# Joined head products, epsilon on POOL, weight differences in quarters, and new orders of the engines in an attention and expert kernel

**Profiler page.** How to read it: one execution, slowest core, us unless ns; L and a number is a source line. 1 busy time by engine, 2 the same in 40 slices (tenths; PEclk the granted TensorE clock), 3 DMA queues, 4 the chain that set the end, 5 groups by cost and what they waited for, 6 DMA issues and landing times.

```text
span 634.0 us, 12250 instructions
## 1 busy us (share of the span) xinstructions
PE 508.0 (80%) x3882; PEld 376.9 (59%) x3897; DVE 419.5 (66%) x883; ACT 347.7 (55%) x653; POOL 253.1 (40%) x237
## 2 busy tenths in 40 slices
PE   3673798899899878601388999998999999999980
PEld 2452555666666644501266777776887777877750
DVE  6445448888888765589268888785655656646551
ACT  1210568678677577200178878775656565655530
POOL 4000634344333334100322665445555456544334
PEclk9985689898898799655799999999999999999996
DMA  4368676766756541140134776645323233332323
GB/s 160 123 167 186 183 201 173 213 161 189 210 149 179 151 151 43 42 141 0 43 89 149 173 166 158 156 105 125 60 54 56 46 66 52 59 51 44 34 24 43
DMA packets 57563, 72.55 MB, mean 114 GB/s; under 512 B 18649, under 2 KB 42841, under 8 KB 57369
## 3 DMA queue, kind: packets, MB, share of 16 engines
q1 hardware_dynamic: 45984, 56.03, 31.1%
q0 software_dynamic: 11520, 15.74, 14.9%
HBM read 49.08 MB, written 22.41 MB: 113 GB/s over the span
## 4 chain that ended last, share of the span: by engine, by line
PE 54%; DVE 17%; ACT 8%; issue 5%; DMA 4%; POOL 1%; SPq 0%; ACTq 0%; POOLq 0%; DVEq 0%
PE bank L1257 19%; PE bank L1273 10%; PE bank L1124 4%; PE bank L1110 4%; PE bank L1133 3%; PE bank L1147 3%; PE bank L1078 3%; DMA out<-FB,slot_tok 2%; DVE FB L1021 2%; DVE WE L877 2%; DVE FB L1017 2%; PE bank L1092 2%; PE bank L1228 2%; PE bank L1140 2%; PE bank L1284 1%
## 5 line engine op out<-in xcount | busy, mean ns | idle before, releaser
L1257 PE MATMUL bank<-FB,WE 128*128 128x0 bf16 x1440 | 188.5, 281 | 1.3 <-ACT FB L723 1.2
L1257 PEld LDWEIGHTS bank<-FB,WE 128*128 x1440 | 137.0, 98 | 30.7 <-issue 2.0
L1017 DVE TENSOR_TENSOR FB<-FB,bank 128x512 f32<-128x512 f32 x120 | 82.5, 687 | 105.2 <-ACT FB L730 100.4
L591 POOL DMA_INDIRECT out<-FB,slot_tok x60 | 95.7, 1595 | 103.6 <-DVE FB L1029 95.1
L730 ACT ACTIVATE FB<-bank 128x512 f32<-128x512 f32 x120 | 71.7, 598 | 102.3 <-PE bank L1257 91.3
L1273 PE MATMUL bank<-FB,WE 128*128 128x0 bf16 x720 | 104.1, 280 | 13.3 <-DVE FB L1021 10.3
L582 POOL DMA_INDIRECT FB<-x_parts,slot_tok x60 | 63.9, 1066 | 100.0 <-PE bank L1228 48.2
L1273 PEld LDWEIGHTS bank<-FB,WE 128*128 x720 | 63.8, 97 | 42.1 <-issue 27.2
L1021 DVE TENSOR_TENSOR FB<-FB 128x512 bf16<-128x512 f32 x120 | 82.4, 687 | 0.0
L525 POOL TENSOR_TENSOR WE<-FB,WE 128x1024 bf16<-128x1024 f32 x26 | 55.5, 2138 | 58.5 <-ACT WE L622 58.5
L736 ACT ACTIVATE FB<-FB 128x512 bf16<-128x512 f32 x120 | 74.9, 624 | 0.2 <-DVE FB L1017 0.2
(11 more groups left out here) (173 smaller groups left out, 660.2 us busy)
## 6 DMA issues: line engine op xcount, KB each, us to landing
FB<-w SPq DMA_DIRECT2D x26, 512.0 KB, 5.8
WE<-w SPq DMA_DIRECT2D x44, 256.0 KB
WE<-q_parts SPq DMA_DIRECT2D x32, 200.0 KB
WE<-x SPq DMA_DIRECT2D x16, 256.0 KB, 4.9
q_parts<-FB SPq DMA_DIRECT2D x32, 128.0 KB
x_parts<-WE SPq DMA_DIRECT2D x20, 128.0 KB, 4.2
out<-WE SPq DMA_DIRECT2D x20, 128.0 KB, 4.5
q_parts<-WE SPq DMA_DIRECT2D x16, 128.0 KB
```

Source lines behind the costliest of these rows:

```text
L591: pool.indirect_dma_start(out=out, out_offset=bass.IndirectOffsetOnAxis(ap=slot_tok[:, c:c + 1].bitcast(U32), axis=0), in_=y_sb[c % 2], in ...
L1017: nc.vector.tensor_tensor(hid[k % 2], hid[k % 2], up_bank[k % 2][1][:, :], ALU.mult).then_inc(h_ready, 1)
L1257: ins = nc.tensor.matmul(to, wf[:, bass.ds(at + o, P)], xgT[s % 2][:, 2 * part + kc, :].shape_from_register(long[s % 2]), start=(z == 0), ...
```

**Starting point.**

| what | before |
|---|---|
| time, median of 3 executions | 634.52 us (633.24 to 636.4) |
| profiled execution: its time / its span | 635.76 us / 634.0 us |
| TensorE matmul (PE) busy over the span | 508.0 us, 80% |
| VectorE (DVE) busy | 419.5 us, 66% |
| ScalarE (ACT) busy | 347.7 us, 55% |
| POOL busy | 253.1 us, 40% |
| granted TensorE clock, mean | 0.905 of full speed |

**Task.**

```python
q1, q2 = heads(layernorm(x) @ q1_w.T), heads(layernorm(x) @ q2_w.T)
k1, v1, k2 = heads(ctx @ kv1_w.T)[0], heads(ctx @ kv1_w.T)[1], heads(ctx @ kv2_w.T)[0]
attn1 = softmax(q1 @ k1.T * SCALE); attn2 = softmax(q2 @ k2.T * SCALE)
o = (attn1 - (lambda_1 - lambda_2 + 0.1) * attn2) @ v1          # heads joined: 256 wide
o = o * rsqrt(mean(o * o) + 1e-6) * norm_w
x = x + o @ proj_w.T + proj_b
h = layernorm(x)
w, idx = top_k(softmax(h @ gate_w.T), 2); w = w / sum(w)
g, u = split(h @ gate_up_proj[e].T, 2)
x = x + sum over the two experts e of w[e] * (silu(g) * u) @ down_proj[e].T
```

**Change tried.** The products of the heads with the reciprocal sums are made for both branches in one VectorE instruction, over two banks, and so are the two reciprocals. Epsilon is added on POOL, in front of the power. A weight difference of 1024 columns becomes four of 256. The negation covers both tiles at once. All five plans are new. In the set-up the small tensors and the first two weight pieces are loaded earlier; the third row group of the key stack, and the queries of batch 1, go out behind the loads of batch 0's stacks, for which the upper key part is read twice from its one copy; the inputs of batch 2 are turned in the set-up, and batch 0's maxima in the plans. Core of the diff:

```diff
@@ -104,12 +104,13 @@
-        o_sb = big(TPB * D).rearrange("p (t n) -> p t n", t=TPB)
+        o_ab = big(TPB * 2 * D).rearrange("p (t a n) -> p t a n", t=TPB, a=2)
+        o_sb = o_ab[:, :, 0, :]
@@ -184,7 +184,8 @@
-        bank = [ctx.enter_context(nc.psum_tensor(f"bank{i}", [P, 512], F32)) for i in range(8)]
+        banks = ctx.enter_context(nc.psum_tensor("bank", [P, 8, 512], F32))
+        bank = [banks[:, i, :] for i in range(8)]
@@ -298,28 +301,29 @@
-            ("S", 1, 0), ("Q", 1, 2), ("SC", 2, 1), ("S", 2, 0), ("SC", 3, 1), ("S", 3, 0), ("OT", 0, -1), ("S", 4, 0), ("LG", 0, -2), ("SC", 4, 1),
-            ("S", 5, 0), ("SC", 5, 1), ("S", 6, 0), ("X2", 1, -2), ("SC", 6, 1), ("S", 7, 0), ("SC", 7, 1), ("DT", 1, -1), ("PV", 0, 0), ("S", 8, 0),
-            ("SC", 8, 1), ("S", 9, 0), ("SC", 9, 1), ("PJ", 0, -1), ("S", 10, 0), ("S", 11, 0), ("PV", 1, 0), ("S", 12, 0), ("OT", 1, -1),
-            ("XT", 0, 3), ("SC", 10, 1), ("SC", 11, 1), ("S", 13, 0), ("PV", 2, 0), ("S", 14, 0), ("PJ", 1, -1), ("MT", 0, 1), ("S", 15, 0),
-            ("LG", 1, -2), ("Q", 0, 3), ("SC", 0, 2), ("PV", 3, 0), ("X2", 0, -1), ("SC", 1, 2), ("S", 0, 1), ("DT", 0, 0))
+            ("DT", 0, -1), ("S", 2, 0), ("SC", 2, 1), ("S", 3, 0), ("X2", 0, -2), ("SC", 3, 1), ("S", 4, 0), ("S", 5, 0), ("PV", 0, 0),
+            ("OT", 0, -1), ("S", 6, 0), ("S", 7, 0), ("SC", 4, 1), ("SC", 5, 1), ("DT", 1, -1), ("PJ", 0, -1), ("SC", 6, 1), ("S", 8, 0),
+            ("S", 9, 0), ("SC", 7, 1), ("PV", 1, 0), ("XT", 0, 3), ("LG", 0, -2), ("SC", 8, 1), ("SC", 9, 1), ("X2", 1, -2), ("S", 10, 0),
+            ("S", 11, 0), ("SC", 10, 1), ("Q", 0, 3), ("SC", 11, 1), ("OT", 1, -1), ("S", 12, 0), ("PV", 2, 0), ("S", 13, 0), ("PJ", 1, -1),
+            ("MT", 0, 1), ("S", 14, 0), ("S", 15, 0), ("LG", 1, -2), ("Q", 1, 3), ("PV", 3, 0), ("SC", 0, 2), ("S", 0, 1), ("S", 1, 1), ("SC", 1, 2))
...
-            ("OC", 0, -1), ("E", 3, 0), ("XH", 1, -2), ("E", 4, 0), ("SQ", 0, -1), ("E", 5, 0), ("C2", 1, -2), ("H", 1, 0), ("E", 6, 0), ("E", 7, 0),
-            ("E", 8, 0), ("E", 9, 0), ("OS", 0, 0), ("SQ", 1, -1), ("E", 10, 0), ("E", 11, 0), ("OS", 1, 0), ("E", 12, 0), ("OC", 1, -1),
-            ("H", 2, 0), ("E", 13, 0), ("XC", 0, 3), ("E", 14, 0), ("MC", 0, 1), ("OS", 2, 0), ("E", 15, 0), ("QH", 0, 3), ("OS", 3, 0),
-            ("C2", 0, -1), ("XH", 0, -1), ("H", 0, 1), ("E", 0, 1), ("E", 1, 1), ("QH", 1, 3), ("E", 2, 1))
+            ("E", 1, 0), ("E", 2, 0), ("E", 3, 0), ("C2", 0, -2), ("XH", 0, -2), ("E", 4, 0), ("E", 5, 0), ("OC", 0, -1), ("E", 6, 0), ("E", 7, 0),
+            ("SQ", 0, -1), ("OS", 0, 0), ("H", 2, 0), ("E", 8, 0), ("E", 9, 0), ("OS", 1, 0), ("XC", 0, 3), ("H", 0, 1), ("XH", 1, -2), ("E", 10, 0),
+            ("E", 11, 0), ("SQ", 1, -1), ("C2", 1, -2), ("QH", 0, 3), ("OC", 1, -1), ("E", 12, 0), ("E", 13, 0), ("OS", 2, 0), ("MC", 0, 1),
+            ("E", 14, 0), ("E", 15, 0), ("H", 1, 1), ("QH", 1, 3), ("OS", 3, 0), ("E", 0, 1))
...
-            ("QL", 0, 2), ("LC", 1, -3), ("MX", 0, 1), ("MX", 1, 1), ("N2", 1, -2), ("DV", 0, -1), ("MX", 2, 1), ("MX", 3, 1), ("XL", 0, -2),
-            ("QL", 1, 2), ("LC", 0, -2), ("MX", 4, 1), ("MX", 5, 1), ("LN", 0, 3), ("MX", 6, 1), ("MX", 7, 1), ("DV", 1, -1), ("MX", 8, 1),
-            ("P1", 0, -1), ("MX", 9, 1), ("P2", 0, -1), ("MX", 10, 1), ("MX", 11, 1), ("NEG", 0, 1), ("XL", 1, -2), ("P1", 1, -1), ("LS", 0, 4),
-            ("N2", 0, -1), ("P2", 1, -1))
+            ("QL", 1, 2), ("MX", 0, 1), ("MX", 1, 1), ("DV", 0, -1), ("MX", 2, 1), ("MX", 3, 1), ("N2", 1, -2), ("LN", 0, 3), ("MX", 4, 1),
+            ("MX", 5, 1), ("DV", 1, -1), ("MX", 6, 1), ("MX", 7, 1), ("P1", 0, -1), ("LC", 0, -2), ("MX", 8, 1), ("MX", 9, 1), ("MX", 10, 1),
+            ("P2", 0, -1), ("MX", 11, 1), ("NEG", 0, 1), ("QL", 0, 3), ("XL", 0, -2), ("XL", 1, -2), ("P1", 1, -1), ("N2", 0, -1), ("P2", 1, -1),
+            ("LC", 1, -2), ("LS", 0, 4))
...
-            ("R2", 0, -2), ("L", 2, -1), ("RS", 0, 3), ("R2", 1, -2), ("L", 0, 0), ("RS", 1, 3), ("RM", 0, -1), ("L", 1, 0), ("RM", 1, -1))
+            ("L", 9, -1), ("L", 10, -1), ("L", 11, -1), ("L", 0, 0), ("RM", 1, -2), ("L", 1, 0), ("L", 2, 0), ("R2", 0, -2), ("R2", 1, -2),
+            ("L", 3, 0), ("RS", 0, 3), ("L", 4, 0), ("L", 5, 0), ("L", 6, 0), ("L", 7, 0), ("RS", 1, 3), ("RM", 0, -1), ("L", 8, 0))
...
-            ("W", 1, 0), ("OX", 1, -3), ("OO", 0, -2), ("QOH", 0, 2), ("OO", 1, -2), ("QOL", 0, 2), ("QOH", 1, 2), ("XD", 0, -1), ("QOL", 1, 2),
-            ("W", 2, 0), ("XA", 0, 4), ("QI", 0, 2), ("W", 0, 1), ("OX", 0, -2), ("SH", 0, 1), ("QI", 1, 2))
-        FIRST = {"XT": 2, "XC": 2, "Q": 2, "QH": 2, "QL": 2, "QOH": 2, "QOL": 2, "QI": 2, "LS": 3, "RS": 3, "LN": 3, "XA": 4,
-                 "SC": 1, "MX": 1, "NEG": 1, "MT": 1, "MC": 1, "SH": 1}
+            ("QI", 1, 1), ("OX", 0, -3), ("OX", 1, -3), ("W", 2, 0), ("QOH", 0, 2), ("OO", 0, -2), ("XD", 0, -1), ("QOL", 0, 2), ("W", 0, 1),
+            ("OO", 1, -2), ("QOH", 1, 2), ("QOL", 1, 2), ("XA", 0, 4), ("W", 1, 1), ("QI", 0, 2), ("SH", 0, 1))
+        FIRST = {"XT": 3, "XC": 3, "Q": 2, "QH": 2, "QL": 2, "QOH": 2, "QOL": 2, "QI": 2, "LS": 3, "RS": 3, "LN": 3, "XA": 4, "SC": 1,
+                 "MX": 1, "W": 0}
@@ -376,15 +380,22 @@
+            for k in range(KC):
+                sp.dma_start(pj_sb[:, k, :], projT[k * P:(k + 1) * P, :]).then_inc(smalls_in, 16)
+                sp.dma_start(gate_sb[:, k, :], gateT[k * P:(k + 1) * P, :]).then_inc(smalls_in, 16)
+                sp.dma_start(normw[:, k:k + 1], norm_w[k * P:(k + 1) * P, :]).then_inc(smalls_in, 16)
...
+            sp.dma_start(bias_bc, proj_b.partition_broadcast(P)).then_inc(smalls_in, 16)
+            sp.dma_start(lams[:, 0, :], lam1.partition_broadcast(P)).then_inc(smalls_in, 16)
+            sp.dma_start(lams[:, 1, :], lam2.partition_broadcast(P)).then_inc(smalls_in, 16)
...
-                    sp.wait_ge(w_lo, n - STG + 1)
+                    sp.wait_ge(w_lo, 4 * (n - STG + 1))
...
-                sp.wait_ge(w_lo, n + 1)
+                sp.wait_ge(w_lo, 4 * (n + 1))
@@ -430,43 +447,39 @@
+            for n in range(STG):
+                load_piece(n)
...
+                sp.wait_ge(kh_ready, 4 * a + 4)
+                stack_out(kd, 0, kh, a, kd_out)
...
-                for r, part in ((0, kh), (1, kl), (2, kh)):
-                    stack_out(kd, r, part, a, kd_out)
+                stack_out(kd, 1, kl, a, kd_out)
...
-            for k in range(KC):
-                sp.dma_start(pj_sb[:, k, :], projT[k * P:(k + 1) * P, :]).then_inc(smalls_in, 16)
-                sp.dma_start(gate_sb[:, k, :], gateT[k * P:(k + 1) * P, :]).then_inc(smalls_in, 16)
-                sp.dma_start(normw[:, k:k + 1], norm_w[k * P:(k + 1) * P, :]).then_inc(smalls_in, 16)
-            sp.dma_start(bias_bc, proj_b.partition_broadcast(P)).then_inc(smalls_in, 16)
-            sp.dma_start(lams[:, 0, :], lam1.partition_broadcast(P)).then_inc(smalls_in, 16)
-            sp.dma_start(lams[:, 1, :], lam2.partition_broadcast(P)).then_inc(smalls_in, 16)
-            for a in range(2):
-                queries_out(1, a)
-                queries_lo_out(1, a)
...
-            sp.wait_ge(kd_out, 16 * 6)
+            sp.wait_ge(kd_out, 16 * 4)
...
+            for a in range(2):
+                stack_out(kd, 2, kh, a, kd_out)
+            for a in range(2):
+                queries_out(1, a)
+                queries_lo_out(1, a)
+            sp.wait_ge(kd_out, 16 * 6)
...
-            for n in range(STG):
+            for n in range(STG, SPLIT_FIRST + STG):
...
-            shifts(0)
-            for n in range(STG, SPLIT_FIRST + STG):
-                load_piece(n)
@@ -519,10 +532,11 @@
-            def lo_part(n):
+            def lo_part(n, quarter):
...
+                c = slice(quarter * CH // 4, (quarter + 1) * CH // 4)
...
-                nc.gpsimd.tensor_tensor(lo, stage[n % STG], hi, ALU.subtract).then_inc(w_lo, 1)
+                nc.gpsimd.tensor_tensor(lo[:, c], stage[n % STG][:, c], hi[:, c], ALU.subtract).then_inc(w_lo, 1)
@@ -540,15 +554,21 @@
+            def add_epsilon(w, t, src, src_sem, k, mul, eps, done):
+                pool.wait_ge(src_sem, k + 1)
+                nc.gpsimd.tensor_scalar(veps[:, w, t:t + 1], src, mul, eps, ALU.mult, ALU.add).then_inc(done, 1)
+
...
+                    add_epsilon(0, t, mv[:, 0, t, 1:2], ln1_stats, TPB * b + t, 1.0, 1e-5, ln1_var)
...
+            pool.wait_ge(xn_ready, TPB)
@@ -557,19 +577,21 @@
-                lo_part(n)
+                for quarter in range(4):
+                    lo_part(n, quarter)
...
+                    add_epsilon(0, i, mv[:, 0, i, 1:2], ln1_stats, TPB * b + i, 1.0, 1e-5, ln1_var)
...
-                    pool.wait_ge(ss_ready, TPB * b + i + 1)
-                    nc.gpsimd.tensor_scalar(veps[:, 2, i:i + 1], sumsq[:, i:i + 1], 1.0 / D, 1e-6, ALU.mult, ALU.add).then_inc(rms_var, 1)
+                    add_epsilon(2, i, sumsq[:, i:i + 1], ss_ready, TPB * b + i, 1.0 / D, 1e-6, rms_var)
...
```

(79 more changed lines are left out.)

**Outcome.** Change in run time: -3.9%.

| what | before, same runs | after |
|---|---|---|
| time, median of 4 executions | 633.88 us (633.1 to 636.4) | 608.86 us (606.88 to 614.74) |
| ratio, 95% interval | | 0.9614 (0.9536 to 0.9692) |
| profiled execution: time / span | 635.76 / 634.0 us | 606.88 / 605.2 us |
| second to eighth transposed maxima (six batches) | 141.26 us | 123.57 us |

The kernel is faster by 25 us by the medians; the two profiled executions lie 28.8 us apart in their spans. The transposed maxima (TensorE's short transposes of line 1100 before, 1117 after, one pair a batch) are a mark that every batch leaves. They cut the two profiled executions in three: up to the second mark 85.81 us became 77.86 (8.0 less), the six batches 141.26 became 123.57 (17.7 less, 2.9 a batch), and the rest 406.93 became 403.77 (3.2 less).

What follows compares the result with a forecast made beforehand. TensorE was taken to set the pace of attention, up to about 270 us, its idle 1.9 us a batch being the ceiling. 634.5 - 8.5 (batches) - 6 (set-up) - 0.5 (drain) gave 619.5 us, range 610 to 632.

Steps and rivals of the forecast that it cites:

- A 2 us hold of VectorE's small product behind POOL's difference makes TensorE stand: Attention batches: VectorE's small product lasts 2.00 us, ending just as POOL's weight difference ends; TensorE then stands 1.35 us.
- quarters bound the hold to roughly 0.6 us: Attention batches: POOL's weight difference of 2.13 us, cut in four, bounds the wait by roughly 0.6 us.
- 1.2 us less a batch, the 1.9 us of TensorE's idle time being the ceiling: Attention: 1.2 us less in each of seven batches, about 8.5 us; TensorE's idle 1.9 us a batch is the most.
- Joined product, one reciprocal and epsilon on POOL save 0.6 us a tile on the way to TensorE: VectorE's steps per tile in attention: joined product saves about 0.2 us, one reciprocal another 0.26, epsilon 0.15.
- The set-up gains 6 us; its longest wait, 5.67 us, is for ScalarE's copy of the turned maxima behind weight pieces that load late: Set-up: TensorE waits 5.67 us for that copy; early pieces, less ahead of first stacks, inputs turned before save 6 us.
- The drain gains 0.5 us: Drain: shorter VectorE steps and one more POOL step give 0.5 us less.
- The new orders might make engines wait for each other: Loop: waits between engines lose 0.7 us in each of eight batches, about 640 us; chance of slower 0.08.

**Why the prediction was right in direction and short in size.**

The main cause of the 25 us is that VectorE's division of the heads no longer stands behind a whole POOL weight difference of 2.13 us, so that TensorE no longer stands for it, and most of the stretches at half clock behind such stands are gone too. With the difference cut in quarters and nothing else changed the kernel took 623.6 us, 0.9801 (0.9756 to 0.9846) of before, which is 12.6 us or half of the gain. With the new orders and all old instructions it took 628.1 us, and cutting the difference there brought 609.8 us. The rest is the new set-up, about 7.5 us, and the new plans, some 3 to 7 us.

- *A 2 us hold of VectorE's small product behind POOL's difference makes TensorE stand (forecast).* Right, and the estimate that quarters bound the hold to roughly 0.6 us was near. The small product's median fell from 1088 ns to 462 ns, its longest from 2001 to 654 ns, with quarters alone; its median is 176 ns with all of the change. The Trainium skill, SBUF — State Buffer, section "SBUF: two separate sides", says that VectorE and GpSimd share a pair of ports by an exclusive lock, and that a VectorE instruction with two SBUF inputs meets it against a GpSimd instruction that reads SBUF. The traces agree: with whole differences such instructions took up to 2.0 us (small product), 2.4 us (sum of the heads) or 2.3 us (bias addition), while the products that read PSUM stayed at 423 to 426 ns (old form) or 691 to 693 ns (joined) in all 16 tiles. In the kernel before, one more kind was held: the norm of the residual, with one SBUF tensor as input and two columns of scalars, took up to 1.28 us behind a difference instead of 0.40.
- *1.2 us less a batch, the 1.9 us of TensorE's idle time being the ceiling (forecast).* This is the step that failed: the term was 8.5 us for seven batches, so 7.2 for six. The six batches between TensorE's second and eighth transposes of the maxima (one pair a batch, used as a mark) took 17.7 us less, of which up to 3.3 us is a shift of that mark among its neighbours. Idle time was no ceiling, as in the kernel before each stand of about 1.7 us for the summed heads (the last step of the division) was followed by about 3.4 us at half clock, in which TensorE was busy and so did not look idle. The half-clock loss, (1 - granted clock) x time summed over the six batches, was 11.9 us before and 1.7 us after; idle time fell by 5.6 us, from 12.7 to 7.1. The granted clock, 0.92 over these batches, was in the profile before and was not put in the sum.
- *Joined product, one reciprocal and epsilon on POOL save 0.6 us a tile on the way to TensorE (forecast).* Mis-sized: with all these added to the quarters in the old orders the kernel took 622.8 us against 623.6 us. The two reciprocals of 0.26 us became one of 0.36, so that saved 0.16 and not 0.26 us; the two products of 0.42 us became one of 0.69, as forecast. VectorE was 7 us less busy over six batches, and the time did not follow. They matter where they move the division out of a whole difference's way: in the new orders with whole differences, 607.9 us with them and 628.1 us without them.
- *The set-up gains 6 us; its longest wait, 5.67 us, is for ScalarE's copy of the turned maxima behind weight pieces that load late (forecast).* The size was near: 7.5 us with the new set-up and old plans. The wait was read rightly: in the kernel before ScalarE waited for the first piece until 63.06 us, and the copy came behind both. But the place of that copy was not worth anything by itself. With it put ahead of the pieces and nothing else changed the time was 636.7 us, a ratio of 1.0002 (0.9972 to 1.0032): the copy of the turned inputs then stood behind the same pieces, and TensorE waited 3.3 us for it there and 4.4 us at its next turn, behind a later piece. With all of the change the first piece was copied at 57.46 us, the first scores start 3.1 us earlier without a wait for stacks that shows, the next inputs are turned before them, and the first score of the exponentials came at 64.15 us instead of 72.00. Which of its moves carries how much was not tried.
- *The drain gains 0.5 us (forecast).* From the last mark to the end it was 3.2 us less, part of it again the shift of the mark. It was not taken apart.
- *The new orders might make engines wait for each other (the other side named in the forecast).* They did so only with the old instructions, and even there the kernel stayed below before, at 0.9865. With the new ones they brought 6.8 us by medians, from 615.7 to 608.9 us, runs on two chips whose intervals overlap; by the ratios it is 3 us. What of the new plans does it was not tried.

The measured 608.86 us lies 1.1 us under the range that was given (610 to 632) and 10.6 us under the forecast of 619.5. Most of that distance is the half-clock loss, 10.2 us less over the six batches, which the sum did not have.

**What to carry to other kernels.**

Before calling an engine's idle time the ceiling of a gain, look at the granted clock in fine slices behind each stand: a stand of 1.7 us cost 3.4 us in the kernel before. Where VectorE and POOL both work from SBUF, look for instructions of VectorE that end with a POOL instruction; cut the POOL work where VectorE's is short and waited for. A new order that happens to avoid such a meeting can lose it again with a change of lengths (607.9 and 628.1 us here, with whole differences), while with the differences cut both came out alike (608.9 and 609.8 us).

**What the hardware showed that was not expected.**

- TensorE's clock fell to 0.50 after each stand of some 1.7 us in all for the summed heads in the kernel before, and stayed there for about 3.4 us although TensorE was then fully busy. It is not the length of the stand alone: with the new orders and old instructions two stands of 1.57 us of six were not followed by a fall, after the change stands of 1.25 and 1.34 us were not, while its one fall came behind stands of 0.69 and 0.89 us. What decides was not tried.
- Four POOL differences of 256 columns take 671 ns each by their median, 2.7 us together against 2.13 us for one of 1024. With these and epsilon POOL was 68.9 us busy in the six batches instead of 57.2, and no run shows a cost of it.
- A VectorE instruction that takes 175 ns at its fastest and starts 0.17 us behind a POOL instruction is shown as busy for 2.00 us: the hold stands in the duration, not as idle time, and only shortest, median and longest side by side tell it.
